# Loading the attention weights from SyncE behind the control words, in a deformable convolution, scan and block-choice kernel

### What is the reference?

```python
def step(h, p):
    op = jnp.argmax(h[0, 0, :NOPS])
    q = h @ p['wq'][op]; k = h @ p['wk'][op]; v = h @ p['wv'][op]
    attn = jax.nn.softmax(jnp.einsum('bqd,bkd->bqk', q, k) * scale, axis=-1)
    y = jnp.einsum('bqk,bkd->bqd', attn, v) @ p['wo'][op]
    h = jnp.where(p['am'][op], y, h)
    z = jax.nn.relu(h @ p['w1'][op] + p['b1'][op]) @ p['w2'][op] + p['b2'][op]
    h = jnp.where(p['fm'][op], z, h)
    return (h, None)
t = t + jax.lax.scan(step, _ln_t(t), blocks)[0]
```

### What was edited?

SyncE issues the load of `wat` in every step, right after it has read the step's control words, and ScalarE's load goes away. The first step's three loads stand ahead of the loop. The feed-forward weights of later steps still wait for `step_over`. After the last step the words name a block past the end, so the block's number is taken modulo the number of blocks, and one load of `wat` that nobody reads is issued and waited for ahead of the last wait on the stores. `wat` is now loaded in steps without attention too, so VectorE's wait counts steps instead of attention steps.

```diff
--- before.py
+++ after.py
@@ -333,27 +333,48 @@
             regs = control_registers(sp, "sp")
             steps_done, _, _ = counters(sp, "sp")
             layer, op = regs[0], regs[1]
-            sp.wait_ge(ctl_ready, 1)
-            load_control(sp, regs)
-            with sp.While(lambda: sp.snap(layer) < LAYERS):
-
-                with sp.If(sp.snap(steps_done) > 0):
-                    hold(sp, step_over, sp.snap(steps_done))
-                sp.reg_add(steps_done, steps_done, 1)
-                at = sp.snap(sp.snap(layer) * OPS + sp.snap(op), min_val=0, max_val=LAYERS * OPS - 1)
+
+            def chosen_block():
+
+                return sp.snap(sp.snap(sp.snap(layer) * OPS + sp.snap(op)) % (LAYERS * OPS),
+                               min_val=0, max_val=LAYERS * OPS - 1)
+
+            def load_feed_forward(at):
 
                 sp.dma_start(wup, w_up[bass.ds(at, 1), :, :].rearrange("o c n -> (o c) n").unsqueeze(0)
                              .broadcast_to([PAIRS, C, HID + 1])).then_inc(w_up_in, 16)
                 sp.dma_start(wdn, w_down[bass.ds(at, 1), :, :].rearrange("o c n -> (o c) n")).then_inc(w_down_in, 16)
 
+            def load_attention(at):
+
+                sp.dma_start(wat, w_attn[bass.ds(at, 1), :, :].rearrange("o c n -> (o c) n").unsqueeze(0)
+                             .broadcast_to([PAIRS, C, 128])).then_inc(w_attn_in, 16)
+
+            sp.wait_ge(ctl_ready, 1)
+            load_control(sp, regs)
+            first = chosen_block()
+            load_feed_forward(first)
+            load_attention(first)
+            sp.wait_ge(w_up_in, 16)
+            sp.wait_ge(w_down_in, 16)
+            with sp.While(lambda: sp.snap(layer) < LAYERS):
+                sp.reg_add(steps_done, steps_done, 1)
                 hold(sp, w_up_in, sp.snap(steps_done) * 16)
                 hold(sp, w_down_in, sp.snap(steps_done) * 16)
+                hold(sp, w_attn_in, sp.snap(steps_done) * 16)
                 hold(sp, ctl_ready, sp.snap(steps_done) + 1)
                 load_control(sp, regs)
 
+                at = chosen_block()
+                load_attention(at)
+                with sp.If(sp.snap(layer) < LAYERS):
+                    hold(sp, step_over, sp.snap(steps_done))
+                    load_feed_forward(at)
+
 
             sp.wait_ge(fin_ready[0], 1)
             store(sp, 0)
+            hold(sp, w_attn_in, sp.snap(steps_done) * 16 + 16)
             sp.wait_ge(out_stored, 16 * HALVES)
 
 
@@ -588,11 +609,6 @@
                 act.reg_add(steps_done, steps_done, 1)
                 with act.If(act.snap(regs[2]) > 0):
                     a = act.snap(attns)
-                    at = act.snap(act.snap(regs[0]) * OPS + act.snap(regs[1]), min_val=0, max_val=LAYERS * OPS - 1)
-
-                    act.dma_start(wat, w_attn[bass.ds(at, 1), :, :].rearrange("o c n -> (o c) n").unsqueeze(0)
-                                  .broadcast_to([PAIRS, C, 128])).then_inc(w_attn_in, 16)
-
                     act.activation(unused[:, 1:2], ones[:, :], ACT.Exp).then_inc(exp_table, 1)
                     act.wait_ge(exp_table, a + 1)
                     act.wait_ge(qkv_done, 3 * a + 1)
@@ -846,7 +862,7 @@
                 dve.reg_add(steps_done, steps_done, 1)
                 with dve.If(dve.snap(regs[2]) > 0):
                     a = dve.snap(attns)
-                    dve.wait_ge(w_attn_in, 16 * a + 16)
+                    dve.wait_ge(w_attn_in, dve.snap(steps_done) * 16)
                     dve.wait_ge(wbd_zeroed, 1)
 
                     for q in range(PAIRS):
```

### What did one profiled run look like?

The page is one execution under the profiler, slowest core; times in us unless marked ns, Lnnn a source line. Parts: engine busy times, 40 slices in busy tenths (PEclk is TensorE's granted clock), DMA queues, the critical chain, the costliest instruction groups (busy, mean ns, idle before and its releaser), DMA issues.

```text
span 323.6 us, 5936 instructions
## 1 busy us (share of the span) xinstructions
PE 260.9 (81%) x2363; PEld 153.4 (47%) x2370; DVE 241.9 (75%) x190; ACT 219.1 (68%) x326; POOL 170.4 (53%) x103
## 2 busy tenths in 40 slices
PE   8898999998896344767697859858998987978893
PEld 3355777775541000333574446435866643345530
DVE  0259999980559899999999999999999832216731
ACT  1057777774377999999989999899973511334541
POOL 1430000000375999999999999999999700000000
PEclk9999999999998555597759885895599799999998
DMA  5200000000012000000000000000000000000001
GB/s 174 117 0 2 2 0 2 2 4 0 2 42 55 0 0 1 2 0 2 1 2 2 2 0 0 2 2 1 3 2 2 0 2 12 4 16 0 0 0 32
DMA packets 2506, 4.00 MB, mean 12 GB/s; under 512 B 687, under 2 KB 1712, under 8 KB 2480
## 3 DMA queue, kind: packets, MB, share of 16 engines
q1 hardware_dynamic: 2216, 3.45, 3.6%
q10 hardware_dynamic: 264, 0.20, 0.2%
HBM read 2.59 MB, written 0.26 MB: 9 GB/s over the span
## 4 chain that ended last, share of the span: by engine, by line
PE 38%; DVE 19%; POOL 17%; issue 14%; DMA 4%; ACT 3%; another core or an unknown queue 3%; SPq 1%; DVEq 0%; ACTq 0%; POOLq 0%
POOL pool L445 17%; DVE pool L774 10%; PE ps L989 7%; PE ps L999 4%; PE ps L1126 3%; DVE pool L274 3%; PE ps L923 2%; PE ps L1093 2%; DMA pool<-x_dram 2%; PE ps L1237 2%; PE ps L1306 2%; PE ps L1037 2%; PE ps L1134 1%; PE ps L1115 1%
## 5 line engine op out<-in xcount | busy, mean ns | idle before, releaser
L774 DVE TENSOR_TENSOR_SCAN pool<-ps,pool 128x1024 f32<-128x1024 f32 x63 | 143.9, 2289 | 4.8 <-POOL pool L445 2.7
L445 POOL TENSOR_TENSOR pool<-pool 128x1024 f32<-128x1024 f32 x58 | 134.9, 2349 | 6.1 <-ACT pool L560 5.2
L1093 PE MATMUL ps<-pool,picks 96*128 96x512 bf16 x120 | 51.0, 519 | 38.7 <-DVE pool L774 38.7
L570 ACT ACTIVATE ps<-ps,a_cols 128x1020 f32<-128x1020 f32 x64 | 69.5, 1085 | 9.3 <-DVE pool L751 7.4
L560 ACT ACTIVATE pool<-ps 128x1024 f32<-128x1024 f32 x58 | 59.2, 1021 | 5.9 <-PE ps L1093 2.8
L507 ACT ACTIVATE pool<-ps 128x1024 f32<-128x1024 f32 x36 | 34.9, 1023 | 13.2 <-PE ps L989 13.2
L1115 PE MATMUL ps<-pool 128*32 128x112 f32 x1024 | 41.1, 299 | 0.0
L274 DVE TENSOR_TENSOR pool<-pool 128x2048 f32<-128x2048 f32 x18 | 40.1, 2284 | 0.9 <-ACT pool L488 0.9
L1115 PEld LDWEIGHTS ps<-pool 128*32 128x32 f32 x1024 | 31.8, 126 | 18.5 <-issue 18.4
L408 POOL MEMSET pool<- 128x4096 f32 x1 | 3.5, 3512 | 67.3 <-DVE tn L713 67.3
L1093 PEld LDWEIGHTS ps<-pool,picks 96*128 96x128 bf16 x120 | 8.0, 109 | 60.6 <-DVE pool L774 58.7
(11 more groups left out here) (163 smaller groups left out, 250.8 us busy)
## 6 DMA issues: line engine op xcount, KB each, us to landing
pool<-ssm_w_dram SPq DMA_DIRECT2D x1, 896.0 KB, 8.8
pool<-pool SPq DMA_DIRECT2D x12, 64.0 KB, 2.0
pool<-offset_w_dram SPq DMA_DIRECT2D x1, 576.0 KB, 6.7
cst<-const_dram SPq DMA_DIRECT2D x1, 426.0 KB, 7.2
pool<-x_dram SPq DMA_DIRECT2D x2, 128.0 KB
pool<-conv_w_dram SPq DMA_DIRECT2D x1, 144.0 KB, 7.1
pool<-w_up_dram SPq DMA_DIRECT2D x2, 64.5 KB
out_dram<-pool SPq DMA_DIRECT2D x1, 128.0 KB
```

The lines of the kernel that those rows point to most:

```text
L445: pool_e.tensor_tensor(dbx[e % 3], bx, delta_wide[n % 2], ALU.mult).then_inc(pool_dbx_ready, 1)
L570: act.activation(decay[:, :, 1:HW], decay[:, :, 1:HW], ACT.Exp, scale=a_cols[:, PER * g + j:PER * g + j + 1]).then_inc(da_ready, 1)
L774: dve.tensor_tensor_scan(state[e % RING], slot(e), dbx[e % 3], 0.0, ALU.mult, ALU.add)\
L1093: ins = pe.matmul(slot(e)[:, column_half(c)], picks[:, j * 128:(j + 1) * 128], stack[0:96, g * SEQ + c * BANK:g * SEQ + (c + 1) * BANK], s ...
```

### How long did it take before?

| | us |
|---|---|
| measured, median of 3 (lowest to highest) | 327.73 (326.4 to 331.86) |
| span of the profiled execution (its own time is not given) | 323.6 |
| first step: last control word written, first weights issued | 270.38, 271.75 |
| second step: control words written, `wat` issued by ScalarE | 278.92, 282.30 |
| busy in the span: TensorE, VectorE, ScalarE | 260.9, 241.9, 219.1 |

### What was expected?

The prediction took TensorE's 1.81 us wait for the attention weights' copies, ahead of the second step's projections, to bound the gain. Sum: 327.7 - 1.65 + 0.2, about 326.2 us; range 324.3 to 328.8 us.

### What happened to the run time?

Faster: a run takes 0.72% less time than it did.

The changed kernel took 324.04 us (median of 19 runs, lowest 322.36), the kernel before 326.41 us in the 19 runs beside it: a ratio of 0.9928, 95% interval 0.9905 to 0.9952, or 2.35 us less, with an interval of 1.6 to 3.1 us. The profiled execution took 323.32 us, and its span is 321.5 us where that of before is 323.6. The ratio and its interval leave out executions in a slow state, among them one of the changed kernel at 568.16 us.

The account below looks back on a forecast made before the run.

Parts of the forecast that it names:

- The bound: Between the two layer steps: gain limited to TensorE's 1.81 us wait, as warm-up products run until 285.28 whatever the weights do.
- The projections' term: Start of the second step's projections: 1.81 us of waiting less a little dispatch, 1.6 to 1.7 us gained, summed as 1.65.
- SyncE's first load: Ahead of the first step: SyncE's load loses a loop test and a branch, gains a modulo; 0.3 us either way.
- The strongest way to the other side: Modulo costs SyncE one to two microseconds before the first weights and again before the last store; about 329.5 us.
- The end's term: At the end SyncE issues one useless load ahead of its store; 0.2 us allowed for sharing queues.
- that delay (0.28 us): SyncE's last store near 318.5 instead of 318.22, behind the useless load; ScalarE's store begins only at 319.16.
- the starting level: Time of the kernel before, from which the forecast sum started: 327.7 us.
- The forecast saving of 1.45 us: Whole kernel: 1.65 us gained at the projections, less 0.2 us for sharing queues, taken from 327.7 us.

### Why the prediction named the right cause and the wrong level

**Main cause of the measured outcome.** The load of the second step's attention weights left the chain that sets the end. ScalarE had issued it at 282.30 us, only after its last work of the first step, and it landed at 285.91; TensorE waited 1.81 us for the copies of these weights. SyncE now issues it at 279.94 and the copies are done at 284.06, so TensorE goes from its warm-up products straight to the projections, 1.98 us earlier counted from the first feed-forward product. Putting the load behind the feed-forward weights, with everything else of the change kept, gave back 1.45 of these 1.98 us in the trace. The ratio went from 0.9928 to 0.9977 (interval to 1.0009), but not by this alone: the end of that execution was 0.57 us longer as well, where the load that nobody reads, and SyncE's store behind it, went out later too (the store by 0.18 us, counted from the output sum).

**The Trainium skill, DMA: Bandwidth & Descriptors, Rules for kernel authors,** says of overlapping a DMA with compute to issue it early and wait on its semaphore late, so that the fixed setup cost overlaps. The trace agrees: the load takes about as long as before (3.1 us against 3.61), but VectorE has the data before TensorE wants it.

**The bound was right.** The prediction said that the gain is not the whole load but only TensorE's wait for it, since the warm-up products run on regardless. Nine more of them in the changed kernel moved the projections by 1.94 us, the full length by which the row grew; in the kernel before they cost 0.07 us, once a stretch at a lower clock is taken off. So the warm-up products set the start after the change and the load did before.

**The projections' term was a little small.** It was put at 1.65 us, 1.81 less some dispatch. It measured 1.98: there was no dispatch to take off, since after a busy TensorE the first projection starts with the last warm-up product's modelled end, 0.16 us ahead of it, and not behind it.

**SyncE's first load was about right, and the modulo costs next to nothing.** The prediction allowed 0.3 us either way for a loop test and a branch less and a modulo more. The whole computation of the block number is 0.23 us on SyncE's chain with the modulo and 0.19 without, and without the loop test and branch the first weights go out 0.36 us earlier after the control words (1.15 against 1.51). From the first choice to the first feed-forward product it is 0.04 us more all the same. Whether the gain reaches the end is lost in the landing, which scattered from 2.95 to 3.33 us over six executions, with and without an attention load behind it. The strongest way to the other side, a modulo of one to two microseconds, did not happen.

**The end's term has the right sign; its size is not settled.** 0.2 us was allowed for the load after the last step, which nobody reads, sharing queues with the stores; output sum to end grew by 0.34 us in the trace of the change and by 0.11 to 0.91 over the three executions with that load, and leaving it out brought 5.95 us against the 5.83 of before. What these executions do show is that the load delays SyncE's store: it started 0.57 to 0.75 us after the output sum in the three executions with the load and 0.45 to 0.46 in the three without. The prediction had seen that delay (0.28 us) and taken it to be covered by ScalarE's later store; but ScalarE's store, too, starts earlier in the changed kernel, 1.16 us after the output sum against 1.39. The time of the kernel without both unread loads (ratio 0.9917, 0.988 to 0.9955) does not part it from the change.

**What failed is the starting level and, with it, the size of the saving.** The sum began at 327.7 us, a median of three runs that spread from 326.4 to 331.86, and the range was laid round it with 1.9 us below the forecast. In 19 runs beside the changed kernel the kernel before had a median of 326.41, 1.3 us lower. The forecast saving of 1.45 us (327.7 to 326.2, rounded) from there gives about 325.0, inside the range; the measured ratio applied to 327.73 gives 325.4, inside too. The measured 324.04 fell 0.26 us under the lower end of 324.3. So the miss is made of 1.3 us of level and some 0.9 us of saving (2.35 measured against 1.45), and neither alone would have taken the time out of the range. The level itself moves from one set of runs to the next: in the 33 runs beside the experiments the median of the kernel before was 327.6 us again. That the time fell 0.26 us outside is thus partly the draw of the set.

**Of that 0.9 us, not all is explained.** The wait of the projections was put 0.33 us too small. From the first choice to the end the traces differ by 1.69 us, and 0.41 us more between the spans is the load of the input, 6.04 against 5.61 us, in code that is the same. The 2.35 us have an interval of 1.6 to 3.1, so 1.69 is compatible with them; what the remainder is, or whether it is there, stays open.

**A second effect was not foreseen.** With the load late in both, moving it from ScalarE to SyncE made the weights land 0.52 us earlier, counted from the end of the first step (one execution of each). The issue took 1.59 us on ScalarE, partly while SyncE was issuing too, and 0.58 us on SyncE; the two were not parted. The Trainium skill, DMA: Bandwidth & Descriptors, Issuing engines are not separate DMA queues, says that initiating DMAs on several engines at once saves only the sequencer's time to initiate them, usually small beside the DMA. Here the issue alone was 1.59 us on ScalarE, beside a load of 3.61 us from the start of its issue to its landing, so it is not small in this case. In the changed kernel this effect is hidden by the warm-up products: the copies are done 0.85 us before that row ends.

### What carries over to other kernels?

When a load leaves the chain, look in the timeline for what the waiting engine does meanwhile: the gain is the engine's idle time in front of the wait (1.81 us here), not the load's length (3.61 us), and filler work that runs on regardless becomes the next bound. A load that depends only on a choice can go out when the choice is known, not when the engine that used to issue it is free. A forecast of a change under 1% should be made as a difference, with a range for the level that is as wide as the few measured runs are apart.

### What was not expected of the hardware?

- A load of 64.5 KB took between 2.95 and 3.33 us over six executions, whatever stood behind it in its queue; the input's first load took 5.61 to 6.11 us in the five executions whose chain shows it. These spreads, 0.38 and 0.50 us, are together over a third of the 2.35 us measured, and no part of the change.
- In one execution the granted clock was 0.56 over 279.0 to 282.6 us, so mostly at the lower of its two levels (1.2 of 2.4 GHz), where the kernel before had 1.00 in the same eight products. TensorE had been busy for 6.67 of the 9.00 us ahead of it, and for 6.88 of 9.00 in the same stretch of the kernel before, where the clock stayed; what made the difference is open. The eight products took 0.87 us longer.
- A DMA issue took 1.11 to 1.18 us on ScalarE and 0.62 to 0.68 us on SyncE for the store of one output half of 128 KB.
